# A straight-line program instead of a loop, the scan's last product with features on the partitions, and another order of stages, in an edge filter, RWKV and attention kernel on one core

## The chip, the core and the metric

One Trainium2 chip, one of its cores. Its engines run programs of their own and meet at semaphores: PE (TensorE, matrix products into the eight banks of PSUM), DVE (VectorE), ACT (ScalarE), POOL (GpSimd), and SP, which here only issues DMAs. The metric is the device time of one execution in microseconds; smaller is better.

## The reference, cut to what matters

The input is 64 images of 3 x 256 x 256. Each is turned into an edge map, goes through an RWKV-6 layer whose tokens are the rows, and through an attention layer over the half of the tokens with the largest gate. Everything is float32.

```python
h = _L0_tok_ref(x, scharr)              # gray, two Scharr filters, |.| + |.|, / 2
h = h + _L0_attn_ref(_layernorm(h), ...)
h = h + _L0_ffn_ref(_layernorm(h), ...) # top_k of the gate, 16 heads, scattered back

# in _L0_attn_ref, 4 heads of 32 keys and 64 values:
w_ = -jnp.exp(w_)
o = _rwkv6_scan(r_, k_, v_, w_, bonus)  # S = exp(w) S + k v^T; o = r (S + u k v^T)
mean = o.mean(-1, keepdims=True)
var = o.var(-1, keepdims=True)
o = (o - mean) * jax.lax.rsqrt(var + EPS)
o = o.reshape(x.shape[0], x.shape[1], VD) * gn_weight + gn_bias
o = o * jax.nn.silu(g)
return o @ W_o.T
```

## The kernel before

**Units.** Two images make a unit, 512 tokens in four tiles of 128, and there are 32 units. The work of a unit is cut into some 80 stages in four streams: FRONT (gray, edges, first norm, turn), MIX (the token mix and the projections r, k, v, g and the decay w), SCAN (the recurrence, its norm and output projection) and DEPTH (gate, ranking, selection and attention).

**Order.** The table STEP lists the stages in the order in which every engine takes them. A stage's lag says how many units it is behind: a step works on unit s in FRONT, s-1 in MIX, s-2 in SCAN, s-3 in DEPTH, and SHIFT moves some stages one unit ahead. With 32 units and lags from -1 to 3 there are 36 steps. run_steps writes the first five steps out, then a loop (Fori) with a body of two steps that makes 13 turns, so 12 back edges, and then five steps more written out. Inside the loop a semaphore's target is worked out in a register (REGISTER_ALU rows below); outside it is a constant. No scheduler moves anything: the order on an engine is the order of STEP, cut to the stages which that engine has.

**Banks.** Each product gets the next of the eight PSUM banks in the order of STEP (class Ring); PE waits before a fill until the engine that reads the bank's earlier content has drained it.

**The scan.** It is computed as a decayed product of r and k in levels: level 0 to 4 inside blocks of 32 tokens, 5 and 6 inside a tile, the last one (level7, S_FAR) between the two tiles of an image. DVE multiplies k and r by the decay totals after each level (L917, L919), and ACT copies the results into A (within a tile) and A_far (between tiles), both with source tokens on the partitions. The last product, stages av0 and av1, one per image, is o = A^T v: a strip of 32 columns of A is stationary, v's 64 columns of a head stream, and four strips run beside each other in the array (L1211, L1213). The result has tokens on the partitions and features in the columns. w_v had its mean over each head's features taken off at the start, so o has mean zero.

**The norm of o.** ACT squares the bank (L740) into o_sq, DVE sums over the 64 features (L947), POOL adds EPS and raises to -0.5 (L570, L572), DVE multiplies the bank, which is held until then, by the result (gnorm, L956). PE turns o_n to features on partitions (o_turn, L1093), ACT applies gn_weight and gn_bias as scale and bias while copying (L591, to oT), and DVE multiplies with the gate silu(g) (L963). Then PE projects with w_o (out, L1228).

**Gray and windows.** ACT scales the three colours, POOL adds them (L515, L517), and SP copies gray, 20 DMAs for a unit, into overlapping windows of 34 rows (fill_window, L441); the edge products read them (L1085). ACT's next gray waits until PE has finished the edges of the unit before. SP issues the six loads of the next unit's x (L450) after the windows. One semaphore counts all 20 window DMAs.

## Time and profile before

| what | us |
|---|---|
| median of 3 runs | 2217.58 |
| lowest and highest | 2210.35, 2223.85 |
| the profiled execution | 2215.32 |
| its span | 2213.3 |
| PE busy in it | 1952.9 (88%) |
| DVE busy | 1607.7 (73%) |
| ACT busy | 1254.8 (57%) |
| POOL busy | 1062.4 (48%) |

The profile is of one execution. Its span runs from the first to the last instruction on the core; the execution took 2.0 us more. An engine's busy time is the time in which at least one of its instructions ran. The chain goes back from the last instruction to whatever released it, and so on; "issue" is time in which an engine waited for nothing that the profile shows. In the page's 40 slices the first two and the last three are the filling and emptying of the pipeline; the others look alike.

### The profile page before, as it was taken

The page shows a single profiled execution, that of the slowest core. Times are in us where ns is not written, and L with a number is a line of the kernel's source. Part 1 is how long each engine was busy: PE and PEld are TensorE (multiplying, and loading weights), DVE is VectorE, ACT ScalarE, POOL GpSimd, SP SyncE. Part 2 cuts the span into 40 slices and gives each one's busy share as a digit, 9 for nine tenths or more (in the row PEclk, how much of TensorE's full clock was granted, in tenths as well). Part 3 has the DMA queues.
Part 4 walks back from the last instruction along what each step waited for, and adds up shares of the span by engine and source line. Part 5 has one row for each costly group of instructions (what it writes and reads, how often), then busy time and mean ns, then how long its engine had stood idle before and what let it go on. Part 6 is the DMA issues. An engine that isn't in the chain of part 4 may idle for free.

```text
span 2213.3 us, 81145 instructions
## 1 busy us (share of the span) xinstructions
PE 1952.9 (88%) x32640; PEld 1293.4 (58%) x32640; DVE 1607.7 (73%) x3077; ACT 1254.8 (57%) x2305; POOL 1062.4 (48%) x1073
## 2 busy tenths in 40 slices
PE   1579998998999999898998999899898989999976
PEld 0246665665656666565666656566565656666655
DVE  0387887787768777777887868778676887787742
ACT  1356665665656556555665656566565655565541
POOL 2465455445545444544554545544554555455400
PEclk9799999999999999999999999999999999999987
DMA  4221112222111222211122211222211122210000
GB/s 143 76 77 49 62 61 67 70 70 61 39 59 54 71 70 70 61 32 59 62 70 71 61 40 51 62 70 70 62 45 55 55 69 70 70 33 12 12 12 20
DMA packets 129046, 128.61 MB, mean 58 GB/s; under 512 B 9196, under 2 KB 127660, under 8 KB 128684
## 3 DMA queue, kind: packets, MB, share of 16 engines
q1 hardware_dynamic: 126152, 120.76, 17.6%
q8 instruction: 281, 4.60, 0.9%
q10 hardware_dynamic: 2532, 2.58, 0.4%
q14 instruction: 81, 0.66, 0.1%
HBM read 53.45 MB, written 16.78 MB: 32 GB/s over the span
## 4 chain that ended last, share of the span: by engine, by line
PE 70%; issue 9%; DVE 8%; ACT 5%; POOL 5%; DMA 1%; SPq 1%; ACTq 1%; DVEq 0%; POOLq 0%
PE ring_psum L1105 9%; PE ring_psum L1228 6%; PE ring_psum L1085 5%; PE ring_psum L1263 5%; PE ring_psum L1156 5%; PE ring_psum L1129 4%; PE ring_psum L1302 3%; PE ring_psum L1093 3%; PE ring_psum L1211 3%; PE ring_psum L1181 3%; PE ring_psum L1254 3%; PE ring_psum L1344 3%; PE ring_psum L1271 3%; PE ring_psum L1289 2%; PE ring_psum L1323 2%
## 5 line engine op out<-in xcount | busy, mean ns | idle before, releaser
L539 POOL TENSOR_TENSOR mixed<-mixed,xT 128x512 f32<-128x512 f32 x320 | 404.9, 1299 | 597.8 <-DVE mixed L886 597.8
L919 DVE TENSOR_TENSOR r_heads<-r_heads,totals 128x1024 f32<-128x1024 f32 x192 | 271.3, 1413 | 0.0
L886 DVE SCALAR_TENSOR_TENSOR mixed<-ring_psum,vecs,delta 128x512 f32<-128x512 f32 x320 | 219.2, 743 | 49.8 <-PE ring_psum L1129 49.5
L1010 DVE TENSOR_REDUCE peak<-ring_psum 128x4 f32<-128x512 f32 x256 | 161.6, 684 | 118.5 <-PE ring_psum L1302 118.5
L917 DVE TENSOR_TENSOR rk<-rk,totals 128x256 f32<-128x256 f32 x192 | 127.4, 664 | 79.5 <-PE ring_psum L1197 55.6
L1085 PE MATMUL ring_psum<-window,band 102*32 102x512 f32 x1024 | 121.4, 616 | 49.9 <-DMA window<-gray 49.9
L607 ACT ACTIVATE xn<-h,rstd 128x256 f32<-128x256 f32 x256 | 132.5, 589 | 44.4 <-POOL rstd L499 44.4
L1289 PEld LDWEIGHTS ring_psum<-vA,AT 128*32 128x32 f32 x8192 | 88.7, 110 | 96.3 <-issue 92.5
L1197 PE MATMUL ring_psum<-r_heads,rk 128*32 128x64 f32 x5632 | 128.9, 228 | 15.4 <-DVE r_heads L919 14.4
L591 ACT ACTIVATE AT<-ring_psum 128x512 f32<-128x512 f32 x256 | 132.2, 603 | 14.4 <-PE ring_psum L1323 13.9
L570 POOL TENSOR_TENSOR o_var<-o_var,eps 128x8 f32<-128x8 f32 x64 | 13.0, 203 | 248.8 <-DVE o_var L947 248.8
L1105 PE MATMUL ring_psum<-mixed,w_g 128*128 128x512 f32 x256 | 128.6, 625 | 0.0
L1019 DVE SCALAR_TENSOR_TENSOR q_par<-ring_psum,peak_row,q_par 128x256 f32<-128x256 f32 x128 | 55.7, 477 | 96.2 <-PE ring_psum L1311 96.1
L1105 PE MATMUL ring_psum<-mixed,w_k 128*128 128x512 f32 x128 | 81.2, 767 | 49.6 <-issue 49.6
L1228 PE MATMUL ring_psum<-w_o,oT 128*128 128x256 f32 x512 | 123.2, 395 | 1.5 <-DVE oT L963 1.5
L1197 PEld LDWEIGHTS ring_psum<-r_heads,rk 128*32 128x32 f32 x5632 | 95.2, 110 | 46.4 <-issue 24.9
L1289 PE MATMUL ring_psum<-vA,AT 128*32 128x17 f32 x8192 | 101.1, 187 | 24.0 <-issue 19.6
L1156 PE MATMUL ring_psum<-w_v,mixed 128*128 128x256 f32 x512 | 117.4, 383 | 0.0
L591 ACT ACTIVATE v<-ring_psum 128x512 f32<-128x512 f32 x64 | 38.2, 598 | 136.1 <-PE ring_psum L1156 136.1
L1211 PE MATMUL ring_psum<-v,A 128*32 128x64 f32 x4096 | 94.2, 220 | 16.4 <-issue 15.3
L1228 PEld LDWEIGHTS ring_psum<-w_o,oT 128*128 128x128 f32 x512 | 98.0, 196 | 16.3 <-DVE oT L963 2.3
L572 POOL TENSOR_TENSOR o_var<-o_var,minus_half 128x8 f32<-128x8 f32 x64 | 105.0, 1641 | 5.0
(141 smaller groups left out, 4711.2 us busy)
## 6 DMA issues: line engine op xcount, KB each, us to landing
x_in<-in_x SPq DMA_DIRECT2D x192, 256.0 KB, 4.5
window<-gray SPq DMA_DIRECT2D x252, 102.0 KB
window<-gray SPq DMA_DIRECT2D x252, 99.0 KB
out_h<-h SPq DMA_DIRECT2D x64, 256.0 KB, 2.1
window<-gray SPq DMA_DIRECT2D x126, 3.0 KB
window<-gray ACTq DMA_DIRECT2D x4, 102.0 KB
window<-gray ACTq DMA_DIRECT2D x4, 99.0 KB
w_g<-in_w_g SPq DMA_DIRECT2D x1, 256.0 KB
```

The lines of the kernel that those rows point to most:

```text
L539: g.tensor_tensor(m, m, sel(u, xT)[:, f, :, 1:T + 1], ALU.add).then_inc(mixed_ready.sem, 1)
L591: s.activation(out, slots.bank(u, k)[:] if src is None else src, func, **kw).then_inc(slots.drain(u, k), 1)
L886: w.scalar_tensor_tensor(mixed[i % (NMIX - 1)][:, f], mix.bank(u, k)[:], x_bias(i, f), delta[:, f], ALU.add, ALU.mult).then_inc(mix.drain( ...
L919: w.tensor_tensor(r_right, r_right, view(t, at, [[0, NH], [2, blocks], [0, H]]), ALU.mult).then_inc(decayed.sem, 1)
L1010: w.tensor_reduce(view(peak, img * FC * P + 2 * DH * g, [[P, FC], [DH, 2]]), scores, AX.X, ALU.max).then_inc(depth.drain(u, D_SCORE(n)), 1)
L1085: last = mm(out[b * BLK:(b + 1) * BLK, :], band[:, o], window[:, r * per_tile + b].rearrange("p i d -> p (i d)"), start=True, stop=True)
L1105: last = mm(out[0:rows, :], weights(f), x[:, f], start=f == 0, stop=f == FC - 1)
L1156: last = mm(out[:, jj * D:(jj + 1) * D], x[:, f, j * P:(j + 1) * P], w_v[:, f], start=f == 0, stop=f == FC - 1)
L1197: last = mm(out[q, n * cols:(n + 1) * cols], rk_u[:, 1, at:at + BLK], right, start=True, stop=True)
L1211: last = mm(out[q, cols], A[:, (2 * img + t) * NH + hh, q], vals(2 * img + t), start=True, stop=t == 0)
L1228: last = mm(out[:, t * D:(t + 1) * D], oT[:, f, j * P:(j + 1) * P], w_o[:, f], start=f == 0, stop=f == FC - 1)
L1289: last = mm(out[q, cols], AT[:, 4 * g + hh, q], vA[:, img * HF + head], start=True, stop=True)
```

## The change

**Straight program.** run_steps writes all 36 steps out. The loop and its register arithmetic are gone.

**The last product.** av0 and av1 are now one per half of the features (f, two heads of 64 each) and not one per image. v is the stationary operand (64 columns, one head), a tile of A streams with 128 columns, and the two heads of a half fill the upper and the lower half of a bank's partitions. The result has features on the partitions and the 512 tokens in the columns. Per unit it is 24 matmuls instead of 96; the profile counts two PE instructions for each, 48 and 192.

**The norm of o.** ACT squares each bank into o_sq (now the buffer of o_n) and also copies it plain into oT, which frees the bank. A new stage var sums the squares over a head's features as a product on PE: 128 x 32 pieces of o_sq are stationary and half_of, two columns of ones for the two halves, streams (32 matmuls). DVE adds EPS to the 16 sums (tensor_scalar), POOL raises them to -0.5 in one operation, ACT spreads them over the 64 features of each head into o_n (128 x 1024), and PE turns that, as it turned o_n before. DVE then makes oT from oT, the weight and the turned bank, and in a second operation per half adds the bias and multiplies with the gate.

**Waits and loads.** window_ready becomes two events, one for each half of the image rows, so edge0 waits only for the first. ACT's gray waits for the window DMAs of the unit before instead of for its edges. SP, once gray is ready and the earlier edges are done, issues the next six loads first and the 20 window moves after them.

**Order.** STEP is written in another order: it starts with w1 and the scores, which stood last before, gray stands at place 11 instead of 1, and the stages score, peak and gate count to the step after (SHIFT). PSUM banks follow that order.

```diff
 def run_steps(eng, units, stages):
 
-    first, last = min(map(lag, STEP)), units + max(map(lag, STEP))
-    start = max(map(lag, STEP)) + 1
-    turns = max(0, (units - start) // 2 - 1)
...
-    if turns:
-        with eng.Fori(0, turns) as i:
-            step(i, 2, start)
-            step(i, 2, start + 1)
...
+    for s in range(min(map(lag, STEP)), units + max(map(lag, STEP))):
         for stage in STEP:
+            u = Unit(None, 0, s - lag(stage))
+            if 0 <= u.first < units and stage in stages:
                 stages[stage](u)
...
-    (FRONT, "gray"), (DEPTH, "aug0"), (MIX, "add4"), (MIX, "k"), (DEPTH, "top0"), (SCAN, "gnorm0"), (DEPTH, "v"), (SCAN, "gnorm1"), (FRONT, "norm"),
...
+    (MIX, "w1"), (DEPTH, "score0"), (FRONT, "norm"), (DEPTH, "peak0"), (MIX, "r"), (DEPTH, "peak1"), (MIX, "mus4"), (SCAN, "o_turn"),
+    (DEPTH, "aug0"), (MIX, "add4"), (FRONT, "gray"), (MIX, "w2"), (DEPTH, "peak3"), (SCAN, "totals"), (DEPTH, "top0"), (FRONT, "norm2"), (MIX, "k"),
...
@@ SP @@
                 sp.wait_ge(*gray_ready.done(u))
+                nxt = back(u, -1)
+                if not opens(u):
+                    wait_banks(sp, Slots.filled, *[(front, back(u, 1), F_EDGE(r, 1)) for r in range(T // P)])
+                    if u.i is not None or nxt.first < units:
+                        load(nxt)
                 for img in range(1 if opens(u) else IMG):
                     fill_window(sp, img)
...
@@ POOL @@
+            def var(u):
+                pool.wait_ge(*scan.drained(u, S_VAR))
+                if exists(u, 1):
+                    pool.wait_ge(*rstd_spread.done(back(u, 1)))
+                g.tensor_tensor(o_var[:, 1], o_var[:, 0], minus_half[:], ALU.pow).then_inc(o_rstd_ready.sem, 1)
...
@@ ACT @@
                 if exists(u, 1):
-                    wait_banks(act, Slots.filled, *[(front, back(u, 1), F_EDGE(r, 1)) for r in range(2)])
+                    for moved in window_ready:
+                        act.wait_ge(*moved.done(back(u, 1)))
...
+            def av(f):
+                def stage(u):
+                    act.wait_ge(*scan.filled(u, S_AV(f)))
+                    if exists(u, 1):
+                        act.wait_ge(*logit_ready.done(back(u, 1)))
+                    s.activation(o_sq[:, f], scan.bank(u, S_AV(f))[:], ACT.Square, scale=DV ** -0.5).then_inc(o_sq_ready.sem, 1)
+                    copy(u, scan, S_AV(f), oT[:, f], readers=[(scan, back(u, 1), S_OUT(IMG - 1))] if exists(u, 1) else [])
+                return stage
+
+            def var(u):
+                act.wait_ge(*o_rstd_ready.done(u))
+                s.activation(o_n[:].rearrange("p j (h d) -> p (j h) d", h=NH), view(o_var, NT * NH, [[1, NT * NH], [0, DV]]), ACT.Copy).then_inc(rstd_spread.sem, 1)
...
@@ DVE @@
+            def var(u):
+                dve.wait_ge(*scan.filled(u, S_VAR))
...
+                w.tensor_scalar(o_var[:, 0], scan.bank(u, S_VAR)[:, 0:NT * NH], EPS, None, ALU.add).then_inc(scan.drain(u, S_VAR), 1)
 
             def scan_turn(u):
                 for f in range(FC):
+                    dve.wait_ge(*scan.drained(u, S_AV(f)))
+                    dve.wait_ge(*scan.filled(u, S_TR(f)))
+                    w.scalar_tensor_tensor(oT[:, f], oT[:, f], half_gn_w(f), scan.bank(u, S_TR(f))[:], ALU.mult, ALU.mult).then_inc(scan.drain(u, S_TR(f)), 1)
+                for f in range(FC):
                     wait_banks(dve, Slots.drained, (scan, u, S_TR(f)), (mix, u, M_G(f)))
-                    w.tensor_tensor(oT[:, f], oT[:, f], sel(u, g_silu)[:, f], ALU.mult).then_inc(oT_ready.sem, 1)
+                    w.scalar_tensor_tensor(oT[:, f], oT[:, f], half_gn_b(f), sel(u, g_silu)[:, f], ALU.add, ALU.mult).then_inc(oT_ready.sem, 1)
...
@@ PE @@
+            def av(f):
+                def stage(u):
...
+                    for j in range(NT):
+                        img, t = divmod(j, 2)
+                        halves = [(slice(n * DV, (n + 1) * DV), 2 * f + n) for n in range(2)]
+                        vals = lambda j, head: sel(u, v)[:, j, head * DV:(head + 1) * DV]
+                        for rows, head in halves:
+                            last = mm(out[rows, j * P:(j + 1) * P], vals(j, head), A[:, j * NH + head], start=True, stop=t == 0)
+                        for rows, head in halves if t else ():
+                            last = mm(out[rows, j * P:(j + 1) * P], vals(j - 1, head), A_far[:, img * NH + head], start=False, stop=True)
...
+            def var(u):
+                pe.wait_ge(*o_sq_ready.done(u))
+                out = enter(u, scan, S_VAR)
+                for f in range(FC):
+                    for j in range(NT):
+                        for q in STRIPS:
+                            last = mm(out[q, j * NH + 2 * f:j * NH + 2 * f + 2], o_sq[:, f, j * P + q.start:j * P + q.stop], half_of[:], start=True, stop=True)
+                last.then_inc(scan.fill(u, S_VAR), 1)
```

On PE, before, where the loop begins: the second image's last product, the jump into the body, and the first products of the step.

```order
L1213 MATMUL ring_psum<-v,A_far 32x64 x4
L275 UNCONDITIONAL_BRANCH
L275 ISA
L1074 ISA
L1105 MATMUL ring_psum<-mixed,w_k 128x512 x2
L154 ISA
L154 REGISTER_ALU x3
L1311 MATMUL ring_psum<-ident,peak 128x128 x2
```

On PE, after, the end of a step and the start of the next (its L1081 is w_r, L1117 w1, L1288 the scores, L1069 o_n the turn of the spread norm).

```order
L1249 MATMUL ring_psum<-selT,f_k 128x256 x4
L1249 MATMUL ring_psum<-selT,f_q 128x256 x4
L1199 MATMUL ring_psum<-half_of,o_n 32x2 x32
L1117 MATMUL ring_psum<-mixed,w_w 64x256 x4
L1288 MATMUL ring_psum<-kT_par,q_par 128x128 x16
L1081 MATMUL ring_psum<-mixed,w_r 128x512 x2
L1105 MATMUL ring_psum<-low_g,w_x2g 128x512 x2
L1069 MATMUL ring_psum<-ident,o_n 128x128 x8
```

No branch or register row is left there. Between the variance product and the turn that depends on it stand w1, the first scores, r and mus4; before, the two last products, k, v and r stood ahead of the turn.

On PE, after, around the last product (L1187, L1189), from the depth turn (L1069 o_att) on.

```order
L1069 MATMUL ring_psum<-ident,o_att 128x128 x4
L1173 MATMUL ring_psum<-r_heads,rk 32x128 x8
L1321 MATMUL ring_psum<-f_o,o_attT 128x256 x4
L1164 MATMUL ring_psum<-r_heads,rk 64x256 x4
L1330 MATMUL ring_psum<-pick,slot_of 128x256 x4
L1157 MATMUL ring_psum<-r_heads,rk 128x512 x2
L1069 MATMUL ring_psum<-ident,key 128x128 x4
L1187 MATMUL ring_psum<-A,v 64x128 x4
L1189 MATMUL ring_psum<-A_far,v 64x128 x2
L1187 MATMUL ring_psum<-A,v 64x128 x4
L1189 MATMUL ring_psum<-A_far,v 64x128 x2
L1227 MATMUL ring_psum<-before,ones_bf 128x256 x4
```

On PE, before, the same place.

```order
L1263 MATMUL ring_psum<-selT,f_q 128x256 x4
L1085 MATMUL ring_psum<-window,band 32x512 x16
L1302 MATMUL ring_psum<-kT_par,q_par 128x128 x16
L1181 MATMUL ring_psum<-r_heads,rk 128x512 x2
L1302 MATMUL ring_psum<-kT_par,q_par 128x128 x16
L1211 MATMUL ring_psum<-v,A 32x64 x20
L1213 MATMUL ring_psum<-v,A_far 32x64 x4
```

The far product (L1181, now L1157) stood between two groups of scores ahead of the last product; now only the four turns of the key follow it.

## Rows read from the trace of the kernel before

**Rows 1.** The page's head and the busy share of PE.

```profile
span 2213.3 us, 81145 instructions
...
PE 1952.9 (88%) x32640; PEld 1293.4 (58%) x32640; DVE 1607.7 (73%) x3077; ACT 1254.8 (57%) x2305; POOL 1062.4 (48%) x1073
```

**Rows 2.** The chain in order of time: start us, us, what.

```profile
269.05 3.66 PE ring_psum L1228 x16
...
331.47 3.65 PE ring_psum L1228 x16
...
381.27 3.86 issue
385.13 3.77 PE ring_psum L1105 x4
...
1903.63 3.65 PE ring_psum L1228 x16
...
1965.27 3.65 PE ring_psum L1228 x16
```

**Rows 3.** Waits of PE: engine, line, waited for; us in total, times, longest.

```profile
PE ring_psum L1105 <- issue: 49.6, 12, 4.3
PE ring_psum L1093 <- DVE o_att L1032: 24.2, 31, 0.8
PE ring_psum L1093 <- DVE key L983: 21.0, 29, 1.1
...
PE ring_psum L1211 <- issue: 15.3, 16, 1.4
...
PE ring_psum L1213 <- issue: 7.5, 14, 1.4
```

**Rows 4.** Timeline of PE in two steps without a back edge: start us, us, then the group.

```profile
192.63 0.77 PE L1211 MATMUL ring_psum<-v,A 128*32 128x64 f32 x40
...
195.46 1.98 PE L1105 MATMUL ring_psum<-mixed,w_k 128*128 128x512 f32 x4
...
274.37 0.44 PE L1165 MATMUL ring_psum<-head_of,oT 128*32 128x4 f32 x32
274.64 0.68 PE L1197 MATMUL ring_psum<-r_heads,rk 128*32 128x64 f32 x32
...
299.70 2.05 PE L1254 MATMUL ring_psum<-pick,xn 128*128 128x128 f32 x16
...
322.69 1.88 PE L1105 MATMUL ring_psum<-mixed,w_r 128*128 128x512 f32 x4
...
325.38 1.17 PE L1323 MATMUL ring_psum<-q_par,kT_par 32*128 32x128 f32 x32
...
326.85 1.08 PE L1141 MATMUL ring_psum<-mixed,w_w 128*64 128x256 f32 x8
327.86 1.13 PE L1129 MATMUL ring_psum<-low_g,w_x2g 32*128 32x512 f32 x4
```

**Rows 5.** Groups by form: count | busy us, mean ns of one | idle before.

```profile
L539 POOL TENSOR_TENSOR mixed<-mixed,xT 128x512 f32<-128x512 f32 x320 | 404.9, 1299 | 597.8 <-DVE mixed L886 597.8
...
L572 POOL TENSOR_TENSOR o_var<-o_var,minus_half 128x8 f32<-128x8 f32 x64 | 105.0, 1641 | 5.0
...
L963 DVE TENSOR_TENSOR oT<-oT,g_silu 128x512 f32<-128x512 f32 x64 | 59.7, 958 | 36.2 <-ACT oT L591 36.2
...
L947 DVE TENSOR_REDUCE o_var<-oT 128x8 f32<-128x512 f32 x64 | 43.6, 681 | 15.9 <-ACT oT L740 15.5
...
L638 ACT ACTIVATE h<-h 128x1024 f32<-128x1024 f32 x32 | 33.4, 1043 | 1.3 <-DMA out_h<-h 1.3
```

**Rows 6.** Busy us in a stretch behind a back edge; then PEclk, DMA share, GB/s.

```profile
385.00:389.00 4.00, 3.87 (x6) 1.70 (x7) 0.00 (x0) 0.00 (x0) 3.92 (x2) 0.50 0.03 6
```

**Rows 7.** Timeline of SP at the start: start us, us, DMA issues.

```profile
58.23 18.77 SPq L441 DMA_DIRECT2D window<-gray  x20
77.05 3.81 SPq L450 DMA_DIRECT2D x_in<-in_x  x6
```

More of the change, by code:

```diff
@@ L672, in v_stage @@
                     copy(u, mix, M_V(n), sel(u, v)[:, 2 * n:2 * n + 2].rearrange("p j d -> p (j d)"),
-                         readers=[(scan, back(u, 2), S_AV(n))] if exists(u, 2) else [])
+                         readers=[(scan, back(u, 2), S_AV(f)) for f in range(FC)] if exists(u, 2) else [])
             def g_stage(f):
@@ L697, in A_readers @@
             def A_readers(u):
-                return [(scan, back(u, 1), S_AV(img)) for img in range(IMG)] if exists(u, 1) else []
+                return [(scan, back(u, 1), S_AV(f)) for f in range(FC)] if exists(u, 1) else []
             def spread_near(u):
@@ L1218, in scan_turn @@
                 for f in range(FC):
[L1219 removed]
+                    turn4(u, scan, S_TR(f), lambda j: o_n[:, j, f * P:(f + 1) * P])
             def out_stage(u):
```

125 lines of the change are left out of this document (36 added, 89 removed).

## The prediction

> **What bounds the kernel now.** I read the page's head first: PE is busy for 88% of the span of 2213.3 us, a share that includes a filling and an emptying pipeline [rows 1]. Then the chain in order of time. The output projection w_o stands in it once a step, so the distance between its starts is the length of a step [rows 2]. Steps with no back edge in them (straight steps, below), one ahead of the loop's first back edge and one behind its last, take 331.47 - 269.05 = 62.42 us and 1965.27 - 1903.63 = 61.64 us, mean 62.03. Inside the loop two steps make a turn, and the twelve turns between 331.47 and 1903.63 take 1572.16 us, 131.01 each. Two straight steps would take 124.06. So a turn costs 6.95 us more than its work, and the chain shows where: an "issue" piece of 3.86 us at the back edge, followed by w_k [rows 2]. Third the waits of PE: "issue" before L1105, 49.6 us in 12 waits, one for each back edge; all the others of a step are small [rows 3]. PE has little else to wait for, so its own work and this gap set the time. What a change gives must come from fewer PE microseconds in a step, from the back edge, or from the short waits.
>
> **The straight program.** It removes 12 back edges. The gap is 49.6 / 12 = 4.13 us. Behind it w_k takes 3.77 us where the same four instructions take 1.98 us elsewhere [rows 2, 4]; the granted clock of that stretch is 0.50, the lower of the two levels (1.2 GHz), after PE had stood still [rows 6]. That is 1.8 us, and the remaining 1 us is the projection behind it and the other engines' restart. I take the whole difference: 12 x 6.95 = **-83.4 us**. The lower bound is the gap alone, 49.6 us. Nothing is late next at that place: the straight steps have the same work in the same order and don't show the gap. The code grows from 12 written-out steps to 36, but the steps ahead of and behind the loop are written out too and are the fast ones.
>
> **The last product.** Now 192 PE instructions of 32 rows x 64 columns per unit. Undisturbed they take from 192.63 to 195.46, 2.83 us [rows 4]. After: 24 matmuls (48 instructions), 64 rows x 128 columns, two at a time in the halves of the array. The trace has no such shape. The nearest row is the selection, 128 rows x 128 columns: 16 instructions in 2.05 us, 0.128 us each [rows 4]. A pair of halves loads as many weights and streams as many columns as one of those, so 24 x 0.128 = 3.07 us, 0.24 more, **+7.7 us** over 32 units. If a pair ran no better than two such instructions it would be 6.1 us, +106; if halves cost half the columns of today's product, 0. Today's product runs four strips at a time, so I take the middle. Against this, today's burst is where PE waits for issue: 15.3 + 7.5 us [rows 3]. A quarter of the instructions in the same time should take that away: **-22.8 us**, at worst 0, if the gap only moves to another place.
>
> **The variance by a product.** 32 matmuls (64 instructions) of 32 rows x 2 columns. The diagonal's product, 32 instructions of 4 columns, goes from 274.37 to 274.64, 0.27 us, so 64 take about 0.56: **+17.9 us**. Not less than that, since the count is twice; the longer end is its full 0.44 us, pipeline included, twice: 28 us [rows 4].
>
> By that row 64 such instructions are cheap. The Trainium skill (TensorEngine Tiling (Array Packing), Instruction Overhead) says that each matmul has about 60 cycles of overhead, so one column costs as much as 60; at 2.4 GHz an estimate from that page is 1.6 us a unit and 51 us in all, and the sum below would be 2170. The trace speaks against it here, since its 32 narrow instructions take 0.27 us together.
>
> **What leaves and joins the other engines.** DVE loses two reductions (681 ns) and two products of as many columns and gets one tensor_scalar of 16 columns; the turned tile is finished by four operations instead of two, the old ones at 958 ns [rows 5]. That is 2.7 us less against some 2 more. ACT trades two scaled copies for two plain ones and one spreading of 128x1024, 1043 ns by the nearest row [rows 5]. POOL trades two additions and two powers of 8 columns (1641 ns) for one power of 16, between 1.64 and 3.28 us, some 2.9 [rows 5]. All three engines have idle time in each step, so none of it counts by itself, only as a chain: variance product, DVE, power, spread, turn. It is 0.3 + 2.9 + 1.05 and some handovers, about 4.5 us. The cover on PE between the variance product and the turn is w1, the scores (by the row of the cross product), r and mus4: 1.08 + 1.17 + 1.88 + 1.13 less the overlaps, about 4.9 us [rows 4]. That is tight; queued behind the waiting turn are w2, k, and the second scores, and behind the waiting ACT its copies of w_low and r.
>
> **The new order.** PE's two regular waits of before are for o_att and for the key, 24.2 and 21.0 us, 0.78 and 0.72 each [rows 3]. In the new order the turn of o_att stands behind the low projection and the key behind the scan's far part, so both should vanish: -45.2. Four places are newly short of work: y behind the copy of o_attT (one level between), the far product behind DVE's last level, the last product behind the copies of A_far (only the key between), and the variance chain. Each can cost between 0 and about 0.75 us, as the two of before did: 0 to 96 us in all. I take 1.3 us a step, 42 us. Net **-3 us**, with the ends at -45 and +51.
>
> **Windows and loads.** SP now puts six loads (3.81 us of issues) ahead of the twenty window moves (18.77 us), and gray stands a tenth of a step later [rows 7]. From gray ready (about 13 us into a step by the durations ahead of it) to the last move issued is 22.6 us, done near 36 to 40; the edges stand at about 48. Covered in the steady state by some 8 us. At the start it isn't covered: there PE already waits for the window, and the loads add up to 3.8 us, of which the halves give a part back: **+3 us**.
>
> **The sum.** 2213.3 - 83.4 + 7.7 - 22.8 + 17.9 - 3 + 3 = 2132.7 us of span. The profiled execution took 2215.3, 2.0 more than its span, and the median of the runs is 2.3 above it: 2137 us.
>
> **Rivals.** (1) *The variance chain becomes the bound; slower than before.* The power stands on POOL behind eight additions of mixed (1299 ns each, 10.4 us in a row) [rows 5]. If DVE hands over the second four late, the power waits for the additions, the spread and the turn for the power, and PE stands still. By my layout POOL is free about 1 us before the variance arrives. It decides from 76 / 32 = 2.4 us a step; with 3.1 us it is +99 on 2137, 2236 us. For it: DVE has ranks, slots and edges in that stretch. Against: DVE's load falls. 7%. (2) *Straight code is fetched no faster than the dense bursts need.* PE then shows issue gaps like today's (22.8 us in 30 waits, 0.76 each) several times a step. It would need 100 more such gaps to cost 76 us; 200 give 2289. Against it: the straight steps of before have no more than two each. 2%. (3) *Gaps move, shortages add up.* The issue gaps stay (+22.8) and all four short places cost their full 0.75 (+54): 2137 + 77, 2214, no change; half of that, 2175, lies in the range. Beyond 2190: 8%. (4) *More is gained*: no new shortage (-42) and the other bursts' gaps go too: 2095 or below. Below 2090: 7%.
>
> **How the numbers follow.** The forecast, a gain of 27 to 127 us, has 76%. The range is the sum with the ends of the waits, 2137 - 45 and 2137 + 54, rounded: 2090 to 2190; 24% is outside, near enough to 2 in 10. About 0.5% (11 us) is what a measurement of this kernel can tell from no change. Faster by over 0.5%: 76 + 7 and 5 of the 8 of case 3, 88%. Within 0.5%: 4%, the other 3 of case 3 and 1 of case 1. Slower: 8%, the rest of case 1 and case 2.
>
> **What would show it.** Steps of about 61 to 62 us between the starts of w_o all along, with no "issue" of 4 us and a granted clock of 1.00 through the middle. The last product as about 3 us for 48 instructions, the variance product as 0.5 to 0.6. No wait for the key or o_att on PE; short ones before y, the far product, the last product or the turn. It would be wrong if the turn waits for the spread by more than 1 us a step, if PE shows issue waits in the straight code, or if edges wait for windows after the start.

## The result, and the profile after

The changed kernel takes **2186.56 us** (2183.65 to 2190.08), the kernel before in the same session 2216.76 us (2210.35 to 2223.85): ratio 0.9864, 95% interval 0.983 to 0.9897. It is faster, but by 30 us where 80 were forecast. The time is inside the range, near its upper end. All times below are medians of executions in the faster of the two states in which a kernel can run. The figures in brackets behind a time are the ratio to the kernel before, measured in the same session, and its 95% interval.

The page's head of the kernel after, against [rows 1]:

```profile
span 2183.9 us, 72520 instructions
...
PE 1946.2 (89%) x30080; PEld 1274.8 (58%) x30080; DVE 1567.3 (72%) x3045; ACT 1265.2 (58%) x2337; POOL 1011.2 (46%) x977
```

PE's busy time has hardly fallen, and its share has hardly risen. The waits of PE, against [rows 3] (engine, line, waited for; us in total, times, longest; L1061 is an edge product, L1214 w_o, L1187 the last product, L1275 the attention's value product, L1173 a level of the scan, L1321 the attention's output product y):

```profile
PE ring_psum L1061 <- DMA window<-gray: 53.4, 3, 33.5
PE ring_psum L1214 <- DVE oT L939: 42.9, 28, 1.5
PE ring_psum L1187 <- ACT A_far L575: 25.0, 31, 1.1
PE ring_psum L1275 <- issue: 19.3, 20, 2.3
PE ring_psum L1173 <- DVE r_heads L905: 13.2, 11, 3.7
PE ring_psum L1173 <- issue: 12.7, 14, 1.6
PE ring_psum L1321 <- ACT o_attT L575: 11.5, 31, 0.7
```

The 49.6 us of "issue" at the back edges are gone, and so are the waits for the key and, but for 2.5 us in three waits, for o_att. In their place stands a new regular wait that is as large as both were: w_o (L1214) for DVE's product of the heads with the gate (L939), 1.5 us a step. The chain in order of time has it ahead of w_o in 28 of the 32 steps that have a w_o, and shows the length of a step (start us, us, what):

```profile
342.26 3.72 PE ring_psum L1214 x16
...
467.89 2.68 DVE oT L939
470.61 3.72 PE ring_psum L1214 x16
...
534.07 2.68 DVE oT L939
536.79 3.29 PE ring_psum L1214 x14
...
1494.68 3.72 PE ring_psum L1214 x16
```

From 342.26 to 1494.68 are 18 steps, 64.02 us each. The straight steps of before (those with no back edge in them) took 62.03 [rows 2]. So there is no back edge any more, but each step has become 2 us longer. DVE and POOL at the same place (start us, us, engine, group):

```profile
595.29 3.65 DVE L939 SCALAR_TENSOR_TENSOR oT<-oT,gn_half,g_silu 128x512 f32<-128x512 f32 x2
```

```profile
595.76 2.63 POOL L505 TENSOR_TENSOR gray<-gray,x_in 128x1024 f32<-128x1024 f32 x1
598.46 2.51 POOL L507 TENSOR_TENSOR gray<-gray,x_in 128x1024 f32<-128x1024 f32 x1
```

The second of the two L939 lasts 2.68 us in the chain while POOL adds the gray image; the quickest takes 0.74. Minimum, median and maximum of the line in ns:

```profile
L939 DVE SCALAR_TENSOR_TENSOR oT<-oT,gn_half,g_silu x64: 740/1068/2669, 149.2 to 2111.5; 128x512 f32<-128x512 f32 x64
```

The product and the variance themselves came out nearly as forecast (PE timeline):

```profile
512.73 0.66 PE L1187 MATMUL ring_psum<-A,v 128*64 128x128 f32 x8
513.21 0.39 PE L1189 MATMUL ring_psum<-A_far,v 128*64 128x128 f32 x4
513.43 0.61 PE L1187 MATMUL ring_psum<-A,v 128*64 128x128 f32 x8
513.87 0.39 PE L1189 MATMUL ring_psum<-A_far,v 128*64 128x128 f32 x4
514.19 1.06 PE L1061 MATMUL ring_psum<-window,band 102*32 102x512 f32 x8
```

```profile
524.60 0.71 PE L1199 MATMUL ring_psum<-half_of,o_n 128*32 128x2 f32 x64
525.25 1.08 PE L1117 MATMUL ring_psum<-mixed,w_w 128*64 128x256 f32 x8
```

Half of the last product goes from 512.73 to 514.19, where the next product starts: 1.46 us, 2.9 for both halves (3.07 forecast). The variance takes 0.65 us to the next start (0.56 forecast).

### The profile page after: what moved, and what is told of

Its sections match the earlier page's. It is cut to its first block, busy times and chain, and to the rows that moved or that the text cites. A ratio compares the mean times of both kernels' runs of the same rounds, so it can differ in the third digit from the quotient of the medians.

```text
span 2183.9 us, 72520 instructions
## 1 busy us (share of the span) xinstructions
PE 1946.2 (89%) x30080; PEld 1274.8 (58%) x30080; DVE 1567.3 (72%) x3045; ACT 1265.2 (58%) x2337; POOL 1011.2 (46%) x977
## 4 chain that ended last, share of the span: by engine, by line
PE 71%; issue 8%; ACT 8%; DVE 8%; POOL 2%; SPq 1%; DMA 1%; ACTq 0%; DVEq 0%; POOLq 0%
PE ring_psum L1081 10%; PE ring_psum L1214 5%; PE ring_psum L1061 5%; PE ring_psum L1249 5%; PE ring_psum L1132 5%; PE ring_psum L1105 5%; PE ring_psum L1173 4%; PE ring_psum L1275 4%; DVE oT L939 4%; PE ring_psum L1069 3%; PE ring_psum L1309 3%; PE ring_psum L1187 3%; PE ring_psum L1321 3%; PE ring_psum L1240 3%; ACT A L691 3%
## 5 line engine op out<-in xcount | busy, mean ns | idle before, releaser
L529 POOL TENSOR_TENSOR mixed<-mixed,xT 128x512 f32<-128x512 f32 x320 | 382.8, 1226 | 652.6 <-DVE mixed L872 652.6
L905 DVE TENSOR_TENSOR r_heads<-r_heads,totals 128x1024 f32<-128x1024 f32 x192 | 238.3, 1241 | 0.0
L513 POOL TENSOR_TENSOR o_n<-xn,f_g 128x1024 f32<-128x1024 f32 x32 | 81.5, 2547 | 299.0 <-ACT xn L592 299.0
L1061 PE MATMUL ring_psum<-window,band 102*32 102x512 f32 x1024 | 128.3, 620 | 53.4 <-DMA window<-gray 53.4
L1214 PE MATMUL ring_psum<-w_o,oT 128*128 128x256 f32 x512 | 120.7, 389 | 43.0 <-DVE oT L939 42.9
L1173 PE MATMUL ring_psum<-r_heads,rk 128*32 128x64 f32 x5632 | 134.0, 228 | 26.2 <-DVE r_heads L905 13.2
L903 DVE TENSOR_TENSOR rk<-rk,totals 128x256 f32<-128x256 f32 x192 | 89.7, 467 | 91.6 <-PE ring_psum L1173 76.8
L835 DVE TENSOR_TENSOR h<-xn,h 128x512 f32<-128x512 f32 x64 | 70.1, 1095 | 99.3 <-ACT xn L575 99.3
L1275 PEld LDWEIGHTS ring_psum<-vA,AT 128*32 128x32 f32 x8192 | 86.2, 110 | 86.6 <-issue 65.6
L1214 PEld LDWEIGHTS ring_psum<-w_o,oT 128*128 128x128 f32 x512 | 95.9, 192 | 61.6 <-DVE oT L939 49.1
L1081 PE MATMUL ring_psum<-mixed,w_g 128*128 128x512 f32 x256 | 128.1, 623 | 1.1 <-issue 1.1
L1173 PEld LDWEIGHTS ring_psum<-r_heads,rk 128*32 128x32 f32 x5632 | 99.5, 109 | 44.5 <-issue 22.8
L1275 PE MATMUL ring_psum<-vA,AT 128*32 128x17 f32 x8192 | 101.3, 186 | 24.2 <-issue 19.3
L939 DVE SCALAR_TENSOR_TENSOR oT<-oT,gn_half,g_silu 128x512 f32<-128x512 f32 x64 | 108.7, 1737 | 0.0
L557 POOL TENSOR_TENSOR o_var<-o_var,minus_half 128x16 f32<-128x16 f32 x32 | 93.1, 2910 | 28.2 <-DVE o_var L930 28.2
L1187 PE MATMUL ring_psum<-A,v 128*64 128x128 f32 x1024 | 82.3, 279 | 25.2 <-ACT A_far L575 25.0
L1132 PEld LDWEIGHTS ring_psum<-w_v,mixed 128*128 128x128 f32 x512 | 95.2, 191 | 12.0 <-issue 0.2
```

The costliest lines, as they stand in the source:

```text
L529: g.tensor_tensor(m, m, sel(u, xT)[:, f, :, 1:T + 1], ALU.add).then_inc(mixed_ready.sem, 1)
L905: w.tensor_tensor(r_right, r_right, view(t, at, [[0, NH], [2, blocks], [0, H]]), ALU.mult).then_inc(decayed.sem, 1)
L939: w.scalar_tensor_tensor(oT[:, f], oT[:, f], half_gn_b(f), sel(u, g_silu)[:, f], ALU.add, ALU.mult).then_inc(oT_ready.sem, 1)
L1061: last = mm(out[b * BLK:(b + 1) * BLK, :], band[:, o], window[:, r * per_tile + b].rearrange("p i d -> p (i d)"), start=True, stop=True)
L1081: last = mm(out[0:rows, :], weights(f), x[:, f], start=f == 0, stop=f == FC - 1)
L1132: last = mm(out[:, jj * D:(jj + 1) * D], x[:, f, j * P:(j + 1) * P], w_v[:, f], start=f == 0, stop=f == FC - 1)
```

## The experiments

The theory after the two traces: the straight program gives what was forecast or more, and the rest of the change gives most of it back, above all because POOL's gray additions now lie beside DVE's L939 (theory O, for order). The rivals: the straight program itself gave less than forecast (B), or the new product and its variance chain cost it (P).

**The straight program alone, and everything but it.** The first is the kernel before with `run_steps` of the change, the second the changed kernel with the old `run_steps` on all engines but SP.

```diff
-    if turns:
-        with eng.Fori(0, turns) as i:
-            step(i, 2, start)
-            step(i, 2, start + 1)
+    for s in range(min(map(lag, STEP)), units + max(map(lag, STEP))):
```

> The kernel before with all 36 steps written out, nothing else changed. Theory A (the back edges cost what the steps of before show, 12 x 6.95 us, and the changed kernel lost the rest of its gain to new stalls in its order): about 2217 - 83 = 2134 us, steps of 62 us, no issue wait of 4 us. Theory B (straight code is worth less than that, since other steps get gaps of instruction fetch in its place): about 2187 us, steps of 63.5 to 64 us as in the changed kernel, with more issue waits on PE.

> The changed kernel with the loop back on every engine but SP, whose program stays straight. Theory A: the back edges come back with their price, less what now hides behind the new stalls: 2187 + 60 to 83, 2247 to 2270 us. Theory B: 2187 + 30, 2217 us or less.

Measured: 2118.85 us (ratio 0.9556, 0.9536 to 0.9576) for the first, 2282.81 us (1.0279, 1.0247 to 1.0311) for the second. The straight program is worth 98.7 us in the old order (2217.55, the kernel before in that session, - 2118.85) and 96.2 in the new one (2282.81 - 2186.56), 8.2 us for each of the 12 back edges, though not all of it is lost at them (see below). Rival B falls. All the rest of the change **costs** 67.7 us (2186.56 - 2118.85). The first kernel ("the straight kernel" from here on) is the base for what follows; its head and waits of PE (L1079 turns, L1183 is a level, L1197 the old last product):

```profile
PE 1910.5 (90%) x32640; PEld 1273.9 (60%) x32640; DVE 1616.3 (76%) x3077; ACT 1250.7 (59%) x2305; POOL 1063.8 (50%) x1073
```

```profile
PE ring_psum L1079 <- DVE o_att L1018: 26.0, 32, 1.1
PE ring_psum L1079 <- DVE key L969: 21.6, 31, 1.1
PE ring_psum L1183 <- DVE r_heads L905: 19.1, 32, 2.2
PE ring_psum L1197 <- issue: 15.8, 17, 1.5
```

**The halves of the loads alone.** The straight kernel with the loads ahead of the window moves, waits per half of the windows, and ACT's gray behind the window DMAs, as in the change.

```diff
-                    pe.wait_ge(*window_ready.done(u))
+                    pe.wait_ge(*window_ready[r].done(u))
```

> The kernel before written out straight, with the waits per half of the loads and nothing else of the change. Theory L0 (the loads are hidden): within 3 us of the straight one, 2116 to 2124 us, with window waits of 50.8/2 as there. Theory L1 (the gray inputs, now behind the window's halves, come late for a step): 5 to 20 us more, 2124 to 2140, and PE's or DVE's waits on the gray loads in the list of waits.

Measured: 2118.82 us (0.9552, 0.952 to 0.9584). No effect can be seen; by the interval it is under some 7 us either way.

**POOL's gray additions at another place.** In the changed kernel, behind the totals of the powers:

```diff
-    (DEPTH, "aug0"), (MIX, "add4"), (FRONT, "gray"), (MIX, "w2"), (DEPTH, "peak3"), (SCAN, "totals"), (DEPTH, "top0"),
+    (DEPTH, "aug0"), (MIX, "add4"), (FRONT, "gray"), (MIX, "w2"), (DEPTH, "peak3"), (SCAN, "totals"), (FRONT, "gray_sum"), (DEPTH, "top0"),
```

> The changed kernel with one stage moved on one engine: POOL's two gray additions stand behind the totals and not ahead of them, so they no longer run while DVE finishes oT (L939). Theory A1 (that operation takes up to 2.67 us instead of 0.74 only because POOL reads two operands from SBUF at the same time, and PE waits 42.9 us in 28 steps for it): L939 near 0.75 us, no wait of PE before w_o, 2187 - 43 = 2144 us. Theory A2 (the operation is slow by itself, three operands in SBUF): L939 stays slow and the time stays at 2187 us. In both the windows come some 4 us later, still ahead of the edges.

Measured: 2197.15 us (0.9913, 0.989 to 0.9936), 11 us more than the changed kernel, where 43 less were expected. The lines of L939 and of DVE's next product of two tensors in SBUF, L887, in this kernel, and PE's wait for the latter:

```profile
L939 DVE SCALAR_TENSOR_TENSOR oT<-oT,gn_half,g_silu x64: 737/746/1095, 151.2 to 2120.4; 128x512 f32<-128x512 f32 x64
```

```profile
L887 DVE SCALAR_TENSOR_TENSOR oT<-rk,vecs x32: 743/2522/2702, 100.0 to 2071.6; 128x512 f32<-128x512 f32 x32
```

```profile
PE ring_psum L1141 <- DVE oT L887: 52.0, 30, 6.8
```

L939 is quick again and its wait gone, and L887 (741 in the middle in the changed kernel) now lasts 2522 and is waited for. The mechanism is confirmed, the cure is not: here the additions slow another operation with both tensors in SBUF, and PE waits for that one. Then behind the delta (POOL's part of the token shift), with SP issuing the window moves ahead of the next loads again:

```diff
-    (MIX, "v"), (DEPTH, "value0"), (MIX, "shift"), (SCAN, "level1"),
+    (MIX, "v"), (DEPTH, "value0"), (MIX, "shift"), (FRONT, "gray_sum"), (SCAN, "level1"),
```

> The changed kernel with POOL's gray additions moved behind the delta (token shift) work of POOL, and the waits for windows ahead of those for the loads. In the changed kernel PE waited 42.9 us in 28 instances for L939 (DVE, 1.07 us in the middle beside 0.74 alone), and with the additions behind the totals 52.0 us in 30 for L887 instead. Theory O (the collision of POOL's additions with DVE's operations on two tensors in SBUF is most of the cost): both L939 and L887 are at 0.74 us and neither is waited for, 43 us go, about 2144 us (2135 to 2160). Rival: the collision only moves to the next operation of DVE that PE waits for (the levels of the powers or the heads' r), 2170 to 2200 us.

Measured: 2371.83 us (1.0668, 1.064 to 1.0696), worse than both theories. Its timeline of DVE and of POOL:

```profile
1014.32 5.26 DVE L858 SCALAR_TENSOR_TENSOR mixed<-delta,vecs,xT 128x512 f32<-128x512 f32 x2 [0.49 <-POOL delta L519]
```

```profile
1014.25 2.20 POOL L503 TENSOR_TENSOR gray<-gray,x_in 128x1024 f32<-128x1024 f32 x1
1016.52 2.51 POOL L505 TENSOR_TENSOR gray<-gray,x_in 128x1024 f32<-128x1024 f32 x1
```

Here two operations that lie beside them take 5.26 us instead of 1.5, and the levels of the powers are behind them on DVE: PE waited 94.5 us for r_heads (13.2 in the changed kernel). I had looked for operations that PE waits for, and overlooked one that merely stands ahead of them in DVE's queue. PE also waited 81.8 us ahead of the selection (L1238), which the profile puts down to "issue", and its mean granted clock was 0.933. These 81.8 us have another source than DVE. ACT waits for the stores of the output before it copies the next h into their buffer, a wait that the changed kernel doesn't show at all, and its copy of pick, which the selection needs, stands behind it:

```profile
ACT h L621 <- DMA out_h<-h: 155.7, 28, 7.8
```

```profile
1051.26 1.06 ACT L621 ACTIVATE h<-h 128x1024 f32<-128x1024 f32 x1 [5.83 <-DMA out_h<-h]
1052.22 0.58 ACT L573 ACTIVATE pick<-ring_psum 128x512 f32<-128x512 f32 x1
```

The selection starts at 1052.90, when that copy is done. SP issues these stores (at 1042.98) behind the 20 window moves and six loads (from 1019.06), and those wait for gray. So later additions cost in two ways: beside DVE, and by holding back SP's queue. No run separates the two.

**The additions narrowed, in either order.** They cover 32 of 1024 columns, in the changed kernel and in the straight one; the gray image then lacks most of green and blue, so these two kernels only tell times. One of the two lines of the edit:

```diff
-                g.tensor_tensor(inner, inner, view(x_in, NT * D, [[D, NT], [1, D]]), ALU.add)
+                g.tensor_tensor(view(gray, 1, [[1, 32]]), view(gray, 1, [[1, 32]]), view(x_in, NT * D, [[1, 32]]), ALU.add)
```

> The changed kernel, but POOL's two gray additions cover 32 of 1024 columns, so they last well under 1 us and touch DVE little (the edges are computed from a gray image that lacks green and blue). Theory O (their collision with DVE's L939 is what PE waits 42.9 us for): this wait goes, L939 is at 0.74 us in the middle, and the time is 2186.6 - 43 = 2144 us (2138 to 2150). Rival (the scaling and the product with the gate are late whatever POOL does): the wait stays over 25 us, and the time over 2165.

> The same narrow additions in the kernel before written out straight (2118.85 us). Theory O says that the old order had the additions where nothing on the path collides: 2113 to 2121 us. Rival (the additions cost as much there, so that they can't explain the difference between the orders): 2105 or less.

Measured: 2140.07 us (0.9631, 0.9602 to 0.966) and 2110.97 us (0.9492, 0.9453 to 0.9531), the second 2 us below what theory O had given. The additions cost 46.5 us in the new order and 7.9 in the old; the difference, **38.6 us**, is what their new place costs. The intervals of the four kernels in it are some 4 to 9 us to either side, so it is clear of them, but good only to some 14 us. In the changed kernel with narrow additions the line is

```profile
L939 DVE SCALAR_TENSOR_TENSOR oT<-oT,gn_half,g_silu x64: 736/744/1097, 149.9 to 2068.3; 128x512 f32<-128x512 f32 x64
```

and nobody on PE but one weight load of 0.2 us waits for it. Between the two narrow kernels 29.1 us are left.

**The additions whole, at a place that fits.** ACT scales the colours a step earlier, behind g1, and POOL adds them once DVE's last level is done (the added wait), where POOL was idle for 16 us and DVE's operations read PSUM.

```diff
-    (MIX, "g1"), (DEPTH, "sum1"),
+    (MIX, "g1"), (FRONT, "gray_scale"), (DEPTH, "sum1"),
...
-    (DEPTH, "y"), (SCAN, "near"), (MIX, "add0"),
+    (DEPTH, "y"), (SCAN, "near"), (FRONT, "gray_sum"), (MIX, "add0"),
...
+                if exists(u, 3):
+                    pool.wait_ge(*decayed.done(back(u, 3)))
```

> The changed kernel with the gray additions whole, but a step earlier: ScalarE scales the colours behind the gate's sigmoid, and POOL adds them after DVE's last level, in a stretch where POOL had been idle for 16 us and DVE's operations (L1019, L973, L978, L872) read PSUM. Theory O: L939 goes to 0.74 us in the middle and nothing else is slowed that PE waits for: 2140 us, as with the narrow additions (2134 to 2148). Rival (DVE's operations on PSUM with a second tensor in SBUF are slowed too, or POOL's additions to the mixes are late): 2155 to 2190, with PE's waits on before or mixed.

Measured: 2146.35 us (0.9652, 0.9608 to 0.9695), 40 us less than the changed kernel. An addition takes 2.18 us at this place, less than beside L939, and DVE's four operations of the line beside it 1.65 us, which is what four of them take in the kernel of 2371.83 us, with POOL idle:

```profile
1062.25 2.18 POOL L507 TENSOR_TENSOR gray<-gray,x_in 128x1024 f32<-128x1024 f32 x1 [8.51 <-DVE r_heads L907]
1064.52 2.18 POOL L509 TENSOR_TENSOR gray<-gray,x_in 128x1024 f32<-128x1024 f32 x1
```

```profile
1062.03 1.65 DVE L1021 SCALAR_TENSOR_TENSOR h<-ring_psum,gate,h 128x256 f32<-128x256 f32 x4
```

Theory O holds with the work left whole, but for one detail. The product with the gate (L941 here) was to be at 0.74 us in the middle; it is at 1.06, since half of them now lie beside POOL's additions to the mixes or its totals. What has gone is the 2.67, and with it PE's wait:

```profile
L941 DVE SCALAR_TENSOR_TENSOR oT<-oT,gn_half,g_silu x64: 737/1064/1185, 163.5 to 2070.7; 128x512 f32<-128x512 f32 x64
```

**The variance product.** The changed kernel with narrow additions and one matmul of 16 columns for the 64 instructions of a step; its variance is not that of the heads, so it too only tells a time.

```diff
-                            last = mm(out[q, j * NH + 2 * f:j * NH + 2 * f + 2], o_sq[:, f, j * P + q.start:j * P + q.stop], half_of[:], start=True, stop=True)
+                last = mm(out[:, 0:NT * NH], o_sq[:, 0, 0:P], ident[:, 0:NT * NH], start=True, stop=True)
```

> The changed kernel with narrow gray additions (2140.07 us) and, of the variance product's 64 narrow matmuls a step, one of 16 columns (the variance it gives is not the heads'). If the product's place on PE costs what it lasts, 32 x 0.65 = 21 us go: 2119 us (2114 to 2124), within 8 us of the old product's 2110.97. If its time was hidden under another wait: over 2130.

Measured: 2125.71 us (0.9567, 0.9521 to 0.9612), 14.4 us less than 2140.07; 21 had been expected, and the intervals of the two runs are 6 and 10 us to either side. On PE the scores, which stand shortly behind, now wait 9.0 us for q_par in 32 waits (2.1 in two before this edit), which takes part of the gain back. The 14.4 us are half of the 29.1.

**The new product in the old order, and the old product in the new.** For the first the changed kernel got the old table, with POOL's power as a stage of its own at the start of a step and ScalarE's and POOL's gray work behind the turn of the heads; for the second the straight kernel got the new table, with the scaling of o (gnorm, one part for each image) behind the last product, ahead of the first and of the second edge product, and POOL's second additions to the mixes moved behind its power.

```diff
-    (MIX, "w1"), (DEPTH, "score0"), (FRONT, "norm"), (DEPTH, "peak0"), (MIX, "r"), (DEPTH, "peak1"), (MIX, "mus4"), (SCAN, "o_turn"),
+    (SCAN, "pow"), (DEPTH, "aug0"), (MIX, "add4"), (MIX, "k"), (SCAN, "var"), (DEPTH, "top0"), (DEPTH, "v"), (FRONT, "norm"),
```

```diff
-    (DEPTH, "rank"), (SCAN, "keep"), (MIX, "add1"), (DEPTH, "slot"), (MIX, "mus0"), (DEPTH, "pick"), (SCAN, "av1"), (FRONT, "edge0"),
+    (DEPTH, "rank"), (SCAN, "keep"), (DEPTH, "slot"), (MIX, "mus0"), (DEPTH, "pick"), (SCAN, "av1"), (SCAN, "gnorm0"), (FRONT, "edge0"), (MIX, "add1"),
```

> The changed kernel (straight, last product with v stationary, variance by a product with ones, halves of the loads), but its stages put back into the order of the kernel before; POOL's power is a stage of its own at the start of a step. Beside the kernel before that was only written out (2118.85 us) it tells what the new product costs without the new order. Theory P (the 68 us lie in the new product and its variance chain): the longer path y, variance product, copy, power 2.9 us, scaling is what PE waits for; 2170 to 2200 us. Theory O (they lie in the new order, above all in POOL's gray additions beside DVE's operations on two tensors in SBUF): only the columns of the product count, 31 x (0.8 to 1.5 us) = 25 to 45 us over 2118.85, so 2143 to 2165 us, and L939's kind of operation (the copy of the scaled heads) below 0.8 us where POOL adds nothing.

> The fourth corner: the product and the variance of the kernel before, in the new order, straight (the scaling of the heads follows each half of the last product, since its banks are needed again; POOL's second additions to the mixes go behind the power). With the old order straight (2118.85 us), the new product in the old order (2247.64) and the changed kernel (2186.56) it splits the 68 us. Theory O (the new order costs by itself, by POOL's additions beside DVE's operations on two tensors in SBUF, the A_far copies and the short places): 2160 to 2190 us, with A_far waits of some 25 us and PE's waits for DVE's product of the heads with the gate. Theory P (the order was made for the new product and costs nothing, the 68 us are the new product's): 2110 to 2135 us. Rival: the scaling now stands between the last product and the edges, and PE waits for it: over 2200 us.

Measured: 2247.64 us (1.0124, 1.0092 to 1.0156) and 2530.25 us (1.1383, 1.1346 to 1.142). In the first the chain runs through the power in each step:

```profile
1001.49 2.92 POOL o_var L558
1004.43 1.07 ACT o_n L734
1005.54 1.09 PE ring_psum L1070 x8
```

So a variance chain can become the bound, in an order that leaves it too little work on PE (56.3 us in 32 waits of the turn for the spread). The time is above both theories' ranges, and it may hold more than the price of the product: with gray moved behind the turn of the heads, ACT here waits 90.0 us for the output's stores, which it doesn't do in the straight or the changed kernel. In the second the rival came true: PE waits 151.6 us for the scaling that stands between the last product and the edges, and 94.7 for the ranks. Each product needs an order of its own, and these two corners don't split the 67.7 us; only the runs with the product and the order of the change do.

**Other places of the order.** The changed kernel with gray as in the run behind the totals, and keep and the first edge between the key and the last product; the straight one with its turns exchanged; the straight one with the sum ahead of the gate and the key behind v; the kernel of 2146.35 us with the low-rank product and y moved.

```diff
-    (SCAN, "av0"), (DEPTH, "rank"), (SCAN, "keep"), ... (SCAN, "av1"), (FRONT, "edge0"),
+    (SCAN, "keep"), (FRONT, "edge0"), (SCAN, "av0"), (DEPTH, "rank"), ... (SCAN, "av1"),
```

> As e3, and the edges' first product and the copy of h (keep) stand between the key's turn and the last product, so that ACT's copies of A_far have 1.9 us more cover. Theory A: PE's wait of 25.0 us for A_far goes too, 2144 - 23 = 2121 us. If ACT, which now copies h and the edges ahead of the squares, becomes late for the variance product, part of it comes back: 2144 us.

```diff
-    (DEPTH, "o_turn"), (SCAN, "logit"), (FRONT, "turn"), (SCAN, "near2"), (DEPTH, "y"), (SCAN, "level3"),
+    (FRONT, "turn"), (SCAN, "near2"), (DEPTH, "o_turn"), (SCAN, "logit"), (SCAN, "level3"), (DEPTH, "y"),
```

> The kernel before written out straight, with two places exchanged: the turn of y and its near product go ahead of the depth product's turn, and level 3 of the powers ahead of y on DVE. In the straight one PE waited 26.0 us in 32 instances for o_att and 21.6 for key. If these waits are set by where the turns stand, up to 20 us go and the time is 2098 to 2112 us; if what is waited for moves with them, it stays at 2115 to 2123; if DVE's order makes y late, 2125 to 2150.

```diff
-    (MIX, "g1"), (FRONT, "norm2"), (DEPTH, "sum1"), ... (DEPTH, "key"), (MIX, "v"),
+    (DEPTH, "sum1"), (MIX, "g1"), (FRONT, "norm2"), ... (MIX, "v"), (DEPTH, "key"),
```

> The kernel before written out straight, with DVE's sum of the attention's output ahead of its work on the gate, and the turn of the key behind the v product on PE. There PE waited 26.0 us for o_att and 21.6 us for key. If both waits are only a matter of place: 2118.85 - 20 to 45 = 2074 to 2099 us. If the work behind moves later with the key (the rank, the slot, the scatter): 2110 to 2125, with new waits for those; if the gate's work is late, its wait at g1's bank.

```diff
-    (MIX, "low"), (DEPTH, "o_turn"), (SCAN, "level5"), (SCAN, "logit"), (DEPTH, "y"), (SCAN, "near"), ... (SCAN, "level6"), (DEPTH, "scatter"), (SCAN, "level7"), (DEPTH, "key"),
+    (DEPTH, "o_turn"), (SCAN, "level5"), (SCAN, "logit"), (MIX, "low"), (SCAN, "near"), ... (SCAN, "level6"), (DEPTH, "y"), (SCAN, "level7"), (DEPTH, "scatter"), (DEPTH, "key"),
```

> The same, with the low-rank product between level 5 and level 6 of the powers, and the attention's projection y between levels 6 and 7, the scatter between level 7 and the last product. It gives the A_far copies and the o_attT copy cover: they were waited for 24.8 and 11.5 us. If waits of the order are the open 29 us: up to 36 us less than the run without it, about 2105 us. If DVE's chain of levels now ends later (level 6 follows level 5 with the low-rank product alone between): PE waits for r_heads instead, 2130 to 2160.

Measured, in this order: 2289.99 (1.032, 1.0297 to 1.0344), 2148.46 (0.9676, 0.9651 to 0.97), 2197.26 (0.9881, 0.9844 to 0.9917) and 2203.45 us (0.9918, 0.9892 to 0.9944). Each is slower than the kernel it was made from, by 93, 30, 78 and 57 us. None was expected to lose that much but the second, whose 2148.46 lies in its worst case (2125 to 2150). In each the waits that were aimed at are gone from the list, and others have come that cost more together: the A_far wait against 83.0 us for the ranks; the o_att and key waits against the next turn (55.4, of which 13.1 were there) and r_heads; the same two against the ranks and the next turn (50.2); and A_far and o_attT against r_heads, o_att, the ranks and pick. The new waits of the four, one line of each:

```profile
PE ring_psum L1227 <- DVE before L973: 83.0, 30, 3.7
```

```profile
PE ring_psum L1079 <- ACT xn L593: 55.4, 32, 11.8
```

```profile
PE ring_psum L1227 <- DVE before L983: 58.3, 32, 1.8
```

```profile
PE ring_psum L1176 <- DVE r_heads L908: 36.6, 38, 3.0
```

The fastest of all the kernels here that compute the whole is the one before written out straight: 2118.85 us, with or without the halves of the loads. It beats both kernels.

## Why the prediction was off

**The straight program: right, and too small.** 83.4 us were forecast, 98.7 measured. The term was worked out as loop turns against straight steps of 62.03 us, but these two were one at either end of the loop. Written out, 25 steps from 332.87 to 1872.96 take 61.60 us each. That is 0.43 us a step, 10 us over the 24 steps of the loop, two thirds of the shortfall. The price is also not all paid at the back edge. Of the two steps of a turn, one has the back edge and the other doesn't (start us, us, what; before):

```profile
399.49 3.65 PE ring_psum L1228 x16
462.03 3.65 PE ring_psum L1228 x16
```

That other step takes 62.54 us here and 63.03 in the mean of the twelve, 1.43 more than 61.60; the step with the back edge takes 67.98, 6.38 more. Over twelve turns that makes 17 and 77 us. PE's waits for issue at the value product go the same way. Neither the rows nor the prediction had them: 19.6 us before, 15.4 of them in those other steps, and 5.9 in the straight kernel.

```profile
PE ring_psum L1289 <- issue: 19.6, 16, 1.9
```

**The last product and the variance: right in mechanism.** The product costs 2.9 us instead of 2.83, some 3 us in all (7.7 forecast). Taking nearly all of the variance product away gave 14.4 us (17.9 forecast). The 60 cycles a matmul of the Trainium skill (TensorEngine Tiling (Array Packing), Instruction Overhead), as the prediction applied them to each of the 64 instructions, would have made 1.6 us a unit and 51 us in all; this trace doesn't agree, since the 64 take 0.65 us, 10 ns each from start to start. The prediction's working also counted twice: the page speaks of matmuls, and these are 32, for which the same estimate is 0.8 us a unit, not far from the 0.65.

**The issue gaps (-22.8 us): wrong.** The straight kernel shows 15.8 + 7.9 us at the old product and 5.9 at the value product (L1275), 29.6 in all; the changed one 19.3 + 12.7 = 32.0, at the value product and a level. At the last product they are gone, as forecast, but as much stands elsewhere, so the step "A quarter of the instructions in the same time should take that away" failed as a gain of time: it gave nothing of its 22.8 us. The prediction had this as half of its rival 3. Why the gaps come where they do, no run shows.

**The places of the new order (-3 us): their sum came true.** The key's wait has gone, of o_att's 2.5 us are left. The four short places cost 11.5 (y) + 25.0 (last product) + 3.8 (far product) + 2.5 (turn) = 42.8 us, against 42 forecast. That the figures agree so well is luck: 42 was a middle of 0 to 96, and the last product alone took more than half. The turn waited for the spread once; rival 1 did not happen, but its mechanism is real, as the new product in the old order shows.

**The step that failed** is "All three engines have idle time in each step, so none of it counts by itself, only as a chain". It costed the four operations that finish the turned tile by their share of DVE's time, and named a chain that ends at the turn. It didn't go on from the turn to w_o, which waits for these operations, and didn't ask what POOL does meanwhile: the new order puts POOL's gray additions there in nearly every step ("gray stands a tenth of a step later" was costed for SP alone). This fifth place, at nothing in the sum, cost 42.9 us in waits of PE, and 38.6 in time by the four runs with whole and narrow additions. With it gone, the kernel takes 2146.35 us, a gain of 76 us (2222.16, the kernel before in that session, - 2146.35) where 80 were forecast.

A part of it could have been read. L963 has a mean of 958 ns [rows 5], but its median is 693 and its longest 2609:

```profile
L963 DVE TENSOR_TENSOR oT<-oT,g_silu x64: 665/693/2609, 141.6 to 2140.0; 128x512 f32<-128x512 f32 x64
```

Seventeen of the 64 last over 1 us, most of them 1.62, and in the trace they lie beside the second gray addition (L517). So the two met in the old order too, but PE waited for L963 only once, 1.5 us. In the new order 58 of the 64 last over 1 us and 28 of them 2.67, one in each of 28 steps, and PE has too little other work ahead of w_o to cover that.

**The ledger.** From the straight kernel's 2118.85 us: gray's new place +38.6, the variance product +14.4, the last product some +3; that leaves 12 us of the 67.7. By the intervals of the runs the 14.4 are good to some 12 us, and the 12 left are not clear of zero. No run isolates them. Over the long middle PE is busy for 1078.43 / 18 = 59.91 us a step after and 1467.34 / 25 = 58.69 in the straight kernel, 1.22 more, of which the two products explain 0.75; it is idle for 4.11 against 2.91, 1.20 more. These are the views (busy us in a stretch: PE, PEld, DVE, ACT, POOL; then PEclk, DMA share, GB/s) of the changed and of the straight kernel:

```profile
342.26:1494.68 1152.42, 1078.43 (x16920) 709.50 (x16921) 886.54 (x1711) 709.91 (x1315) 566.60 (x541) 1.00 0.19 61
```

```profile
332.87:1872.96 1540.09, 1467.34 (x25497) 982.29 (x25496) 1259.54 (x2398) 974.22 (x1799) 824.91 (x825) 1.00 0.21 64
```

The windows and loads (+3) showed no effect, though 3 us would not have shown. What the change shows as one gain of 30 us is a gain of 98.7 and a loss of 67.7.

## What to carry to other kernels

When a change brings a table of orders with it, go through each engine's queue at the new places and ask what runs beside the operations that PE waits for, on POOL above all; a mean well above the median, as of L963 before, was the sign of such a neighbour here. Then ask what stands behind the moved work in its own queue and in those that it releases: the additions behind the delta held back SP's stores, and with them ACT and PE. Try the parts of a change alone: here one of them was worth three times the whole. A wait of 0.8 us a step in a kernel whose PE is busy for nine tenths is not slack to be had by moving one stage: of seven moves made here, one gained, the one that used a stretch where the other engine had been idle for 16 us.

## What the runs showed of the hardware

- A DVE operation on two tensors in SBUF of 128x512 goes from 0.74 to between 2.5 and 2.7 us while POOL adds two tensors of 128x1024 in SBUF, and POOL's own addition from 2.18 to 2.63. DVE operations with one operand in PSUM were not slowed: four L1021 take 1.65 us beside such an addition (kernel of 2146.35 us), and four of them as much with POOL idle (kernel of 2371.83 us).
- The 12 back edges of a loop with a body of two steps cost 98.7 us on this kernel, 8.2 us for each turn: 4.1 us in which PE stands still at the back edge, a stretch at half the granted clock behind it [rows 6], 1.4 us in the step of the body that has no back edge, and the rest not located.
- POOL's power takes 2.91 us for 16 columns, against 1.64 for 8 [rows 5].
- The 64 PE instructions of 32 matmuls of 2 columns take 0.65 us together, in four strips of the array.
